# A vision tower on one core: order of the first bias products, a pre-summed weight, a three-piece centring, later bias loads, and the place of the first attention's scores

## The diff under test

PE starts with 14 small matmuls of ones and then the bias products, ahead of the first transpose. DVE sums the weight over its six blocks (`gsum`), so that PE's column sum is one matmul in place of six. The centring is three instructions of two blocks each, and the projection of tile 0 waits for them piece by piece. ScalarE makes a small copy before it waits for the weight. The loads of the split bias rows and of the bias columns, with SP's wait for `bsplit`, go behind the last patch. `S0` moves from the first place of PE's turn to behind `pv0`.

```diff
+        gsum = cut(late, [0], [128, D])
...
-            sp.wait_ge(s["bsplit"], 2 * N_B - 1)
-            for n in range(N_B):
-                load(brow[n:n + 1, :], bpart[:, n, :], s["brow"])
-            for dst, at_, n in ((b1f[:, :, 0], 0, F), (bvf[:, 0, :, 0], BV_AT, D), (bvf[:, 1, :, 0], BV1_AT, D)):
-                sp.dma_start(dst, wide_rows[0, at_:at_ + n].rearrange("(c p) -> p c", p=128),
-                             allow_slow_non_contiguous=True).then_inc(s["bcol"], 16)
             patch(5)
             patch(6)
             matrix(w1raw, W1T, "w1raw")
...
             for t in range(8, T):
                 patch(t)
             load(row[:, N_ROW_A:N_ROW], rows[0, N_ROW_A:N_ROW].partition_broadcast(128), s["rowb"])
+            sp.wait_ge(s["bsplit"], 2 * N_B - 1)
+            for n in range(N_B):
+                load(brow[n:n + 1, :], bpart[:, n, :], s["brow"])
+            for dst, at_, n in ((b1f[:, :, 0], 0, F), (bvf[:, 0, :, 0], BV_AT, D), (bvf[:, 1, :, 0], BV1_AT, D)):
+                sp.dma_start(dst, wide_rows[0, at_:at_ + n].rearrange("(c p) -> p c", p=128),
+                             allow_slow_non_contiguous=True).then_inc(s["bcol"], 16)
...
+                dve.wait_ge(s["gw"], 2)
+                v.tensor_reduce(gsum, gW.rearrange("p c d -> p d c"), AX.X, ALU.add).then_inc(s["gsum"], 1)
 
             def centre(n):
 
                 dve.wait_ge(s["colsum"], 1)
-                v.scalar_tensor_tensor(gW, spread(ps[:, 5, 0:D], 1, [128, PC, D]), -1.0 / PD, gW, ALU.mult,
-                                       ALU.add).then_inc(s["gwc"], 1)
+                for c in range(0, PC, 2):
+                    v.scalar_tensor_tensor(gW[:, c:c + 2, :], spread(ps[:, 5, 0:D], 1, [128, 2, D]), -1.0 / PD,
+                                           gW[:, c:c + 2, :], ALU.mult, ALU.add).then_inc(s["gwc"], 1)
...
                 if t == 0:
+                    act.wait_ge(s["pool_set"], 1)
+                    a.copy(gam[:, 0:1], mhalf[:])
                     act.wait_ge(s["wproj"], 16)
...
             def sums(n):
 
-                pe.wait_ge(s["gw"], 2)
-                for c in range(PC):
-                    last = m_.matmul(ps[:, 5, 0:D], ones[:], gW[:, c, :], start=(c == 0), stop=(c == PC - 1))
-                last.then_inc(s["colsum"], 1)
+                pe.wait_ge(s["gsum"], 1)
+                m_.matmul(ps[:, 5, 0:D], ones[:], gsum, start=True, stop=True).then_inc(s["colsum"], 1)
+
+            def patch_bias(n):
+
+                keep_warm(14)
                 pe.wait_ge(s["wproj"], 16)
                 pe.wait_ge(s["vec"], 16)
                 for c in range(PC):
...
                 pe.wait_ge(s["xT1"], t + 1)
-                if t == 0:
-                    pe.wait_ge(s["gwc"], 1)
                 if t >= 2:
                     pe.wait_ge(s["z"], N_Z * (t - 1))
                 for c in range(PC):
+                    if t == 0 and c % 2 == 0:
+                        pe.wait_ge(s["gwc"], c // 2 + 1)
                     last = m_.matmul(ps[0:R, 2 + t % 2, 0:D], pT[:, t % 2, c, 0:R], gW[:, c, :],
...
-            sweep((S0, AT_ATT0 + 2), (tr1, 0), (sums, 0, 1), (T6, AT_QKV + 1), (S7, AT_ATT1 + 1),
+            sweep((patch_bias, 0, 1), (tr1, 0), (sums, 0, 1), (T6, AT_QKV + 1), (S7, AT_ATT1 + 1),
...
-                  (pv0, AT_ATT0 + 5), (hidp, AT_CHOICE + 2), (q_, AT_ATT0), (kv_, AT_ATT0),
+                  (pv0, AT_ATT0 + 5), (S0, AT_ATT0 + 2), (hidp, AT_CHOICE + 2), (q_, AT_ATT0), (kv_, AT_ATT0),
```

More of the change, by code:

```diff
@@ L255, in vit_tower @@
         names = """cst ident vec row rowb pos wproj w0 w1raw w2raw wl1 mrow w2nd wlast brows brow bcol stored
-            pool_set cast g2 posb colsum biasps bp0 gw gwc absum bias_ps bias hb0 hb1 hb2 gamps thr low quant bsplit
+            pool_set cast g2 posb colsum biasps bp0 gw gsum gwc absum bias_ps bias hb0 hb1 hb2 gamps thr low quant bsplit
             st1 rs1 tr1 xT1 pj z tn rs2 zn h0
```

## What the kernel has to compute

```python
z = _layernorm(patches, ln1_g, ln1_b)                 # over the 768 numbers of a patch
z = jnp.einsum('bnp,pe->bne', z, W_proj) + b_proj     # 768 -> 256
z = _layernorm(z, ln2_g, ln2_b)                       # then the class token and pos_emb
h = h + _L0_attn_ref(_layernorm(h), ...)   # 16 heads; softmax over the 11 rows with the highest importance
h = h + _L0_ffn_ref(_layernorm(h), ...)    # weights rounded to -1, 0, 1; 256 -> 1024 -> 256
h = h + _L1_attn_ref(_layernorm(h), ...)   # rotary, causal attention
h = h + _L1_ffn_ref(_layernorm(h), ...)    # 3 chosen rows per image go through one more block
```

## The kernel as it stood

| | before |
|---|---|
| median of 3 executions | 381.68 us (374.05 to 381.73) |
| profiled execution: its time, its span | 371.09 us, 369.3 us |
| busy share of the span: PE, DVE, POOL, ACT | 86%, 65%, 47%, 39% |
| granted TensorE clock, mean | 0.941 |
| granted clock in 0-31, 31-45, 45-62, 62-75, 75-90, 90-120 us | 1.00, 0.88, 1.00, 0.87, 1.00, 0.77 |
| DMA rate in 0-16, 16-31, 31-45 us | 235, 113, 274 GB/s |
| chain that ended last, by engine | PE 53%, DVE 27%, DMA 6%, POOL 4% |

### One profiled run, no edit

How to read it: one execution, slowest core, us unless ns; L and a number is a source line. 1 busy time by engine, 2 the same in 40 slices (tenths; PEclk the granted TensorE clock), 3 DMA queues, 4 the chain that set the end, 5 groups by cost and what they waited for, 6 DMA issues and landing times.

```text
span 369.3 us, 7310 instructions
## 1 busy us (share of the span) xinstructions
PE 316.0 (86%) x2635; PEld 250.3 (68%) x2635; DVE 241.1 (65%) x632; ACT 143.9 (39%) x371; POOL 173.2 (47%) x281
## 2 busy tenths in 40 slices
PE   1997998976979999987788989999999986949875
PEld 1885887864767777877777765677776864526763
DVE  2476799568872679957874473676555789586720
ACT  2122576432233345622442145555665753120220
POOL 0388677446630356623352163577766774212001
PEclk9998999899688999999998999999999999767998
DMA  8919920000030000000000011101111110370000
GB/s 217 275 26 258 269 88 0 14 1 0 2 114 2 0 3 2 3 0 2 2 2 0 2 39 49 51 2 50 40 51 51 39 51 2 82 259 25 8 0 11
DMA packets 16984, 19.29 MB, mean 52 GB/s; under 512 B 4457, under 2 KB 14263, under 8 KB 16950
## 3 DMA queue, kind: packets, MB, share of 16 engines
q1 hardware_dynamic: 16854, 18.64, 18.2%
q0 software_dynamic: 96, 0.20, 0.2%
HBM read 16.25 MB, written 2.56 MB: 51 GB/s over the span
## 4 chain that ended last, share of the span: by engine, by line
PE 53%; DVE 27%; DMA 6%; issue 6%; POOL 4%; ACT 2%; SPq 1%; DVEq 0%; POOLq 0%
DMA arena_a<-in_patches 6%; PE ps L1405 6%; PE ps L1377 4%; PE ps L1431 4%; PE ps L1471 4%; PE ps L1336 3%; PE ps L1308 3%; DVE hhi L776 3%; PE ps L1259 3%; PE ps L1408 3%; PE ps L1127 2%; PE ps L1449 2%; PE ps L1365 2%; PE ps L1276 2%; PE ps L1291 2%
## 5 line engine op out<-in xcount | busy, mean ns | idle before, releaser
L476 POOL TENSOR_SCALAR rs<-mv 111x1 f32<-111x1 f32 x66 | 17.5, 266 | 99.9 <-DVE mv L614 79.3
L477 POOL TENSOR_TENSOR rs<-rs,mhalf 111x1 f32<-111x1 f32 x66 | 38.6, 584 | 5.5
L758 DVE TENSOR_TENSOR h<-ps,h 111x256 f32<-111x256 f32 x33 | 13.8, 419 | 29.8 <-PE ps L1336 17.0
L1173 PE MATMUL ps<-folded,arena_a 128*111 128x256 f32 x132 | 32.0, 395 | 0.0
L1377 PE MATMUL ps<-w2q,hhi 128*111 128x256 f32 x88 | 23.1, 297 | 10.0 <-DVE h L758 7.8
L1173 PEld LDWEIGHTS ps<-folded,arena_a 128*111 128x111 f32 x132 | 23.3, 183 | 4.9
L543 POOL TENSOR_TENSOR h<-h,row 111x256 f32<-111x256 f32 x33 | 26.0, 789 | 0.0
L566 POOL TENSOR_TENSOR arena_a<-arena_a 111x512 f32<-111x512 f32 x11 | 13.9, 1267 | 22.4 <-DVE arena_a L789 22.4
L1377 PEld LDWEIGHTS ps<-w2q,hhi 128*111 128x111 f32 x88 | 16.0, 182 | 11.4 <-DVE hlo L777 11.4
L1365 PE MATMUL ps<-xhi,w1q 128*128 128x224 f32 (+1 forms) x96 | 23.2, 286 | 0.0
L548 POOL TENSOR_TENSOR arena_a<-arena_a,sm 111x528 f32<-111x528 f32 x11 | 12.2, 1109 | 23.0 <-DVE sm L753 23.0
(11 more groups left out here) (238 smaller groups left out, 829.9 us busy)
## 6 DMA issues: line engine op xcount, KB each, us to landing
arena_a<-in_patches SPq DMA_DIRECT2D x10, 336.0 KB, 8.6
wide<-v_hbm SPq DMA_DIRECT2D x22, 96.0 KB
v_hbm<-v SPq DMA_DIRECT2D x11, 96.0 KB, 1.7
wide<-in_W1T SPq DMA_DIRECT2D x1, 1024.0 KB, 9.1
wide<-in_W2T SPq DMA_DIRECT2D x1, 1024.0 KB, 14.0
wide<-in_w1f SPq DMA_DIRECT2D x1, 1024.0 KB, 5.3
wide<-in_w2f SPq DMA_DIRECT2D x1, 1024.0 KB, 8.3
out<-h SPq DMA_DIRECT2D x10, 96.0 KB
```

Of the source, the lines that this page charges most:

```text
L476: l(g.tensor_scalar(rs[:, t, 0:1], mv[:, t, 1:2], LN_EPS, None, ALU.add))
L477: l(g.tensor_tensor(rs[:, t, 1:2], rs[:, t, 0:1], mhalf[0:R, :], ALU.pow), shift)
L1173: last = m_.matmul(ps[0:R, 2 + t % 2, 0:D], pT[:, t % 2, c, 0:R], gW[:, c, :], start=(c == 0), stop=(c == PC - 1))
```

## Timing with the edit

Change in run time: -3.2%.

The changed kernel takes 362.54 us (median of 4 executions, 360.33 to 363.66), the kernel before 378.06 us on the same chip; the ratio is 0.968, 95% interval 0.9588 to 0.9772. A second measurement on another chip gave 363.98 us (361.11 to 365.03) against 373.46 us, ratio 0.9749, interval 0.9705 to 0.9793.

A forecast was written before the change was run, and what follows sets the result against it. It took weight centring, patch loads and VectorE to bound the first 60 us, and TensorE's softmax waits the first attention; 7 + 4 + 1.5 = 12.5 us off 381.7 gave 369 us, range 359 to 378.

The forecast's parts named there:

- 7 us from the first 60 us: Chain of weight centring, patch loads and VectorE: earlier start and unheld loads together give about 7 us.
- 4 us from the scores' place: First attention: TensorE's 6.1 us wait for VectorE's softmax overlaps the ranking once scores come later; 4 us.
- 1.5 us from the clock: Granted clock of 0.77 in 90 to 120 us, around the first attention: 1.5 us counted for it.
- The earlier start: One column sum, projection on the weight's first third: start from 16.26 to near 11.5 us, 4.8 us earlier.
- the loads: Patches no longer held by SyncE's split-bias wait; of 17.09 us on the chain only some 2.5 us come back.
- GpSimd's constants: At the start: they come a little less early and may hold back part of the gain; no size given.
- the pace of 5.16 us per turn: From tile 8 on, turns take 5.16 us of VectorE's own work, limiting the loads' gain to some 2.5 us.
- The rival: Mid-turn scores delay each softmax 1.1 us in eleven turns (+12 us), start gains only 7: 387 us; slower: chance 0.05.

## Looking back

### Why the prediction was right, and which step of it failed

The forecast was faster by over 2%, at 369 us, by a sum of 12.5 us: 7 us from the first 60 us, 4 us from the scores' place, 1.5 us from the clock. By the ratio of 0.968 the kernel is 12.0 us shorter than the two executions of before that the ratio compares with (374.05 and 374.44 us), and 9.4 us shorter on a second chip. So direction and sum held, and the range of 359 to 378 us holds 362.54 us. The 6.5 us between 369 and 362.54 lie in the figure that the sum was taken from: 381.7 us was the median of three executions, 7.4 us above those two. That the sum came out is partly luck: its terms were off in opposite directions. The earlier start was to bring some 5 us and brought 0.3, the loads were to bring 2.5 and brought 3.6 to 3.9; the wait at the scores was to bring 4 and brought 1.5, the clock was to bring 1.5 and brought most of another 3.7.

**Main cause.** Two edits made the 10.2 us by which the first attention ends earlier in the profile. First, moving SyncE's wait for the split bias rows and their loads behind the last patch: with the loads alone put back, the lead at the quantizer fell from 4.8 to 1.2 us, and with the old start and the loads moved it was 4.5 us. Second, moving the first attention's scores from the first place of TensorE's turn to behind the value products: with that alone put back, the stage of the first attention took 91.6 us, with it 86.5 us, and in all five profiles that have it together with the moved loads or the new start 86.4 to 86.7 us. These are points within single executions. The times alone don't show it: with one of the two put back the ratios are 0.9815 (0.9734 to 0.9896) and 0.9797 (0.9685 to 0.9908), and their intervals overlap those of the changed kernel.

**The start: the step that failed.** The prediction held that an earlier first projection (16.26 to about 11.5 us) would last, with some 5 us of its 7, and that the loads would bring 2.5 us. The projection did start at 11.85 us. But the lead was given back by tile 6: with the whole new start undone (no matmuls of ones, six column sums, one centring) the first projection was 3.7 us later, tile 6's 0.2 us and the quantizer 0.3 us. The sum of 7 us measured 4.8 us, and nearly all of it belongs to the loads. Two things ate the start's lead. The prediction had named the first, GpSimd's constants, and not priced it: GpSimd is busy with hardly a gap from 14.1 to 29.5 us, its constants began at 15.00 us instead of 16.47 us with the old start, and the second layer norm of every tile stands behind them, so about 1.5 us of the 3.7 us could pass, and tile 5's projection was in fact 1.3 us earlier (30.98 against 32.30 us). This is read from the two traces; constants moved elsewhere were not tried. Then TensorE, which had run ahead, waited 1.97 us, the granted clock fell, and one projection took 4.44 us instead of 2.75 us.

In six of the eight profiled executions TensorE waits 1.97 to 5.18 us ahead of tile 4's or tile 5's projection. In five of them the granted clock fell to 0.50 during the wait or within some 2 us behind it; in the sixth, the kernel before with only the scores moved, TensorE waited 2.19 us, the clock stayed at 1.00 and the next projection took 2.75 us. In the two with the old start and the moved loads the wait is 0.53 and 0.51 us, and the clock stayed too. The page "TensorE: Matmul & The Clock Gate" of the Trainium skill says in its Part 1 on the clock gate that throttled is the default, and activity lifts it. Five of the six traces agree; the sixth shows that a wait of this length does not bring the fall every time.

**Warming.** The matmuls of ones did what they were for. The bias products, 12 instructions, took 2.81 us right behind them, where the 12 of the column sums took 4.09 us of the chain before. It is only that this stretch did not set the end. The same holds for ScalarE's early copy: it pulls the load of the activation table (1.28 us in the trace) from 6.07 to 0.72 us, out of the way of the weight, and the time that this frees is lost again like the rest. The page "ScalarE: Activation LUTs" of the Trainium skill gives about 1283 ns for this load under "What ACT_TABLE_LOAD costs". The trace agrees; the drain of about 1380 ns that the page adds does not show, for before the change the next instruction starts at 7.36 us, 1.29 us after the load began.

**The loads.** The prediction read the pace of 5.16 us per turn of VectorE as the limit from tile 8 on, and so cut what the moved loads bring to 2.5 us. The pace is real and unchanged (45.23 to 50.39 us after). But a pace fixes how long the turns take, not when the first of them starts: the turns that began at 50.02 and 55.18 us begin at 45.23 and 50.39 us. The patches were held back ahead of that row, by SyncE's wait of 11.0 us that came back with the loads, and what they gave is 3.6 us at the quantizer with the new start, and 65.3 to 61.4 = 3.9 us with the old. It is not the clock that gave it: with only the scores moved the clock did not fall in 31 to 45 us and tile 6 came 2.6 us earlier than before, yet the quantizer only 0.7 us. How much of it reaches the end varies from one execution to the next: with the loads put back the attention ended 3.6 us later than in the changed kernel's first profile (159.5 against 155.9 us), and at the same time as in its second, where the stretch behind the quantizer took 3.2 us longer.

**The scores.** 4 us for the wait and 1.5 us for the clock were forecast, 5.4 us were measured (91.9 to 86.5 us). The sum fits, its two terms don't. TensorE's 6.8 us and 1.4 us of waiting at the scores, back with the scores in first place, were gone, and VectorE's ranking no longer stood behind them. But other waits appeared, the largest 4.6 us in four times for GpSimd's normalized softmax. So TensorE's idle time in the stage fell by 1.5 us only, from 10.5 us with the scores put back to 9.0 us. The other 3.7 us go with the clock: the same 690 matmul instructions took 77.4 instead of 81.2 us, at a mean granted clock of 0.96 instead of 0.93. With the scores moved alone, where the clock of the stage stayed low (0.92), the stage was 3.2 us shorter, not 5.4. The rival, that each of eleven turns would lengthen by 1.1 us, fell: the stage got shorter in every kernel with the scores in mid-turn.

**What stays open.** Whether the new start is worth some tenths of a per cent: ratios of 0.9749 with it and 0.9784 with the old one, in intervals about 0.9% and 1.4% wide, do not tell it. The medians over all executions are 2.4 and 3.7 us lower with the new start (362.54 and 363.98 against 364.9 and 367.68 us, the first pair from separate measurements), and nothing here shows why. Nor is it shown whether the higher clock in the attention comes from the scores' place alone: the one profile that has only that edit did not have it. Which part of it (the matmuls of ones, the sum on VectorE, the pieces) does anything was not tried.

### What to carry to other kernels

A lead at the head of a pipeline is worth only what gets past the next stage that has no slack; before pricing an earlier start, look for the engine that is busy without a gap behind it (here GpSimd), and for a load that is held by a wait with nothing to do with it. A wait in the queue that issues transfers delays every load behind it, so loads that are needed late belong behind those that feed the pipeline. And where two engines hand work to and fro within a turn, put first what the other one waits for, and behind it what must wait for the other. What that is worth is not the wait that vanishes, 8.2 us at the scores here, but the idle time left over in the whole stage, 1.5 us less, and what the clock does with it.

### What the runs showed of the hardware that was not expected

The same program with the same lead (61.1 and 61.5 us at the quantizer) reached the next point 8.4 or 11.6 us later, because the granted clock came back from half (0.50, which is 1.2 GHz) near 66 us or past 70 us. The six profiled executions of the other kernels lie close to one or the other value, four at 8.3 to 8.4 and two at 11.6 to 11.8 us. Such 3.2 us are as large as the effect of one edit; points of the pipeline ahead of and behind that stretch, compared one by one, tell edits apart where the total time cannot.

The granted clock reads 1.00 from 0 to 16 us in the kernel before, although its column sums took 4.09 us of the chain for 12 matmuls and the bias products, as many of nearly the same shape, 2.75 us right after them. The 12 column sums alone, all of one shape, took from 661 down to 379 ns each: at the very start the durations tell the clock, not the column.

VectorE's sum over the six blocks, which reads 1536 numbers per partition at a stride, took 2.80 us; the centring of the same 1536 numbers took 1.76 us in one instruction before.
